# Layer 2's local filter as 32x32 products over 2x2 pixel phases, with partitions permuted by DMA

## The diff under test

The 5x5 filter and the pointwise step become one linear map. Pixels are split into 2x2 phases, so that a 5x5 filter touches 3x3 cells, and a block of 8 channels x 4 phases is 32 partitions; each of 9 hops is a 32x32 product, and 16 of them (4 row groups x 4 column groups) make a hop of a tile. GpSimd builds the weights. Channels come in by DMA from 128 channel partitions into cells (16 transfers of 64 KB for a tile), and the sums return in the same way. All pixel columns of layer 2 lie in phase order from its group norm on, and the update of x undoes it. VectorE evacuates the sums, and its taps, and those of ScalarE and GpSimd, are gone. The second source is now worked by groups of heads, both images together, and x is updated once for each source.

```diff
-        pwm = words(o, QKV_TILES * HALF).rearrange("p (t m) -> p t m", t=QKV_TILES); o += QKV_TILES * HALF
-        MATRIX_ORDER = [0, 1, 2, 3, 4, 5]
...
+        taps2 = words(o, QKV_TILES * 144).rearrange("p (t s f a) -> p t s f a", t=QKV_TILES, s=4, f=9); o += QKV_TILES * 144
+        mix2 = words(o, QKV_TILES * 32).rearrange("p (t s c) -> p t s c", t=QKV_TILES, s=4); o += QKV_TILES * 32
...
+        conv_w = [words(o + 1152 * j, 1152).rearrange("p (s f m) -> p s f m", s=4, f=9) for j in range(3)]; o += 3 * 1152
+        staged = [words(o + COLS * j, COLS) for j in range(4)]; o += 4 * COLS
+        cells = [words(o + COLS * j, COLS).rearrange("p (s q) -> p s q", s=4) for j in range(3)]; o += 3 * COLS
...
-        POOL_TILES = [1, 3]
-        DVE_TILES = [0, 2, 4, 5]
-        DVE_UNITS = [(t, b) for b in range(B) for t in DVE_TILES]
...
-        def filter_tap(eng, t, b, a):
-
-            wt = col("dw2_w", t * K5 + a)
-            if a == TENSOR_TAPS[b][t]:
-                return eng.tensor_scalar(filter_acc, tap_view(t, a, b), wt, None, ALU.mult)
-            dst = filter_acc
-            if a == K5 - 1:
-                dst = local[b][t].rearrange("p (y x) -> p y x", y=H)
-            return eng.scalar_tensor_tensor(dst, tap_view(t, a, b), wt, filter_acc, ALU.mult, ALU.add)
...
+            def shuffle_in(n):
+
+                sp.wait_ge(s_qf, CHUNKS * (n + 1))
+                if n >= 3:
+                    sp.wait_ge(s_conv, n - 2)
+                pixels = raw(n).rearrange("p (b a q) -> p b a q", b=B, a=PHASES)
+                for s in range(4):
+                    for a_ in range(PHASES):
+                        sp.dma_start(cells[n % 3][a_::4, s].rearrange("p (b q) -> p b q", b=B), pixels[s::4, :, a_, :]).then_inc(s_in[n], 16)
+
+            def shuffle_out(n):
+
+                t = CONV_ORDER[n]
+                if t == 0:
+                    sp.wait_ge(s_tr, TILES)
+                pixels = local(t).rearrange("p (b a q) -> p b a q", b=B, a=PHASES)
+                sums = evacuated_at(n).rearrange("p (g b q) -> p g b q", g=4, b=B)
+                for g_ in range(4):
+                    sp.wait_ge(s_cve, 4 * n + g_ + 1)
+                    for a_ in range(PHASES):
+                        sp.dma_start(pixels[QUARTER * g_:QUARTER * (g_ + 1), :, a_, :], sums[a_::4, g_]).then_inc(s_lo[n], 16)
+
+            shuffle_in(0)
+            shuffle_in(1)
+            shuffle_in(2)
+            shuffle_in(3)
+            shuffle_out(0)
+            sp.wait_ge(s_qkv, 24)
             sp.dma_start(pw3w, w["pw3_w"].rearrange("(k p) c -> p k c", p=P)).then_inc(s_w3, 16)
+            shuffle_in(4)
+            shuffle_out(1)
+            shuffle_in(5)
+            for n in range(2, QKV_TILES):
+                shuffle_out(n)
...
+            def qkv_chunks(lo, hi):
+
+                for i in range(lo, hi):
+                    n, c = divmod(i, CHUNKS)
+                    t = CONV_ORDER[n]
+                    if n == 0:
+                        pe.wait_ge(s_zc, 7 + c)
+                        pe.wait_ge(s_zca, 1 + c)
+                    if i >= 4:
+                        pe.wait_ge(s_qf, i - 3)
+                    for k in range(HALVES):
+                        m = pe.matmul(psum[:, QKV_BANKS[i % 4], :], qkvw[:, k, t * P:(t + 1) * P], z2[:, k, c * BANK:(c + 1) * BANK],
+                                      start=(k == 0), stop=(k == 1))
+                    m.then_inc(s_qkv, 1)
+
+            def conv_hops(n, lo, hi):
+
+                t = CONV_ORDER[n]
+                if lo == 0:
+                    pe.wait_ge(s_in[n], SHUFFLED)
+                    pe.wait_ge(s_cw, n + 1)
+                    if n >= 1:
+                        pe.wait_ge(s_cve, 4 * n)
+                for f in range(lo, hi):
+                    dy, dx = HOPS[f]
+                    ys, xs = ((max(0, -d), 16 - max(0, d)) for d in (dy, dx))
+                    for s in range(4):
+                        for g_ in range(4):
+                            rows = slice(QUARTER * g_, QUARTER * (g_ + 1))
+                            to = psum[QUARTER * s:QUARTER * (s + 1), CONV_BANKS[g_], :].rearrange("p (b y x) -> p b y x", b=B, y=16)
+                            at = cells[n % 3][rows, s].rearrange("p (b y x) -> p b y x", b=B, y=16)
+                            m = pe.matmul(to[:, :, ys[0]:ys[1], xs[0]:xs[1]], conv_w[n % 3][rows, s, f, :],
+                                          at[:, :, ys[0] + dy:ys[1] + dy, xs[0] + dx:xs[1] + dx],
+                                          start=(f == 0), stop=(f == 8))
+                if hi == 9:
+                    m.then_inc(s_conv, 1)
...
-            def local_set(i):
-
-                n = next(n for n in range(len(Y_UNITS)) if i < sets_before[n + 1])
-                (t, b), tap = Y_UNITS[n], i - sets_before[n]
-                if tap == 0:
-                    pe.wait_ge(s_pwm, MATRIX_ORDER.index(t) + 1)
-                    if n >= 2:
-                        pe.wait_ge(s_yqe, n - 1)
-                    elif n == 1:
-                        pe.wait_ge(s_trc, TILES)
-                if tap == REST_WITHIN[n]:
-                    local_rest(n - 1)
-                dy, dx = divmod(tap, 5)
-                for c, half, to in QUARTERS:
-                    rows, y0 = y_rows(half), dy + 16 * c
-                    pe.matmul(psum[y_rows(to), y_banks(n)[half], :], pwt[t][rows, tap, :], padq[rows, t, b, y0:y0 + 16, dx:dx + W],
-                              start=(tap == 0), stop=False)
...
+            qkv_chunks(0, 20)
+            conv_hops(0, 0, 9)
+            qkv_chunks(20, 24)
             pe.wait_ge(s_qf, 24)
+            pe.wait_ge(s_w2b, 96)
             for n in range(TILES):
                 key_value_step(n)
+                if n < 9:
+                    conv_hops(1, n, n + 1)
+                elif n == 9:
+                    denominators(0)
+                elif n >= 12:
+                    conv_hops(2, n - 12, n - 11)
                 if n >= 1:
                     key_value_product(n - 1)
             key_value_product(TILES - 1)
+            conv_hops(2, 4, 9)
             merge_projection(0)
             merge_projection(1)
+            pe.wait_ge(s_rc, 1)
+            spread_pair(0)
+            conv_hops(3, 0, 2)
+            pe.wait_ge(s_mgc, 2)
+            spread_pair(2)
+            conv_hops(3, 2, 4)
+            pe.wait_ge(s_att, 2)
+            spread_pair(4)
+            conv_hops(3, 4, 6)
+            pe.wait_ge(s_att, 4)
+            spread_pair(6)
+            conv_hops(3, 6, 9)
+            pe.wait_ge(s_att, 8)
+            for i in range(4):
+                project(0, i, (0, 1))
+            conv_hops(4, 0, 9)
+            pe.wait_ge(s_x_half, 4)
+            for i in (4, 5):
+                project(0, i, (0, 1))
+            conv_hops(5, 0, 9)
+            for i in (6, 7):
+                project(0, i, (0, 1))
+            pe.wait_ge(s_cve, 24)
+            pe.wait_ge(s_lo[0], SHUFFLED)
+            pe.wait_ge(s_lo[1], SHUFFLED)
             denominators(1)
+            pe.wait_ge(s_lo[2], SHUFFLED)
+            pe.wait_ge(s_lo[4], SHUFFLED)
+            pe.wait_ge(s_x_half, 8)
+            for n in range(TILES, TILES + 8):
                 key_value_step(n)
                 if n > TILES:
                     key_value_product(n - 1)
+            key_value_product(TILES + 7)
+            pe.wait_ge(s_rc, 2)
+            spread_pair(8)
             merge_projection(2)
+            pe.wait_ge(s_lo[3], SHUFFLED)
+            pe.wait_ge(s_lo[5], SHUFFLED)
+            for n in range(TILES + 8, 2 * TILES):
+                key_value_step(n)
+                if n == TILES + 9:
+                    pe.wait_ge(s_mgc, 3)
+                    spread_pair(10)
+                elif n == TILES + 11:
+                    pe.wait_ge(s_att, 10)
+                    spread_pair(12)
+                elif n == TILES + 13:
+                    pe.wait_ge(s_att, 12)
+                    spread_pair(14)
+                if n > TILES + 8:
+                    key_value_product(n - 1)
+            key_value_product(2 * TILES - 1)
+            pe.wait_ge(s_att, 14)
             for i in range(2):
+                project(1, i, (0,))
+            merge_projection(3)
+            for i in (2, 3):
+                project(1, i, (0,))
+            pe.wait_ge(s_att, 16)
             for i in (4, 5):
+                project(1, i, (0,))
             pe.wait_ge(s_mgc, 4)
+            for i in range(6):
+                project(1, i, (1,))
+            for i in (6, 7):
+                project(1, i, (0, 1))
+
+            pe.wait_ge(s_x_new, 17)
+            keep_clock(4, 4)
...
+            def evacuate_conv(n):
+                dve.wait_ge(s_conv, n + 1)
+                if n >= 4:
+                    dve.wait_ge(s_lo[n - 4], SHUFFLED)
+                for g_ in range(4):
+                    dst = evacuated_at(n)[:, g_ * BANK:(g_ + 1) * BANK]
+                    if CONV_ORDER[n] in (1, 3):
```

(255 more changed lines are left out.)

338 lines of the change are left out of this document (81 added, 257 removed).

## The program it belongs to

```python
qkv = jnp.einsum('bchw,oc->bohw', x, w_qkv)
y = lax.conv_general_dilated(qkv, w_dw, (1, 1), [(2, 2), (2, 2)], feature_group_count=w_dw.shape[0], dimension_numbers=dn)
y = lax.conv_general_dilated(y, w_pw, (1, 1), [(0, 0), (0, 0)], feature_group_count=w_pw.shape[0] // w_pw.shape[1], dimension_numbers=dn)
mqkv = jnp.concatenate([qkv, y], axis=1)
mqkv = mqkv.reshape(B, -1, 3 * DIM, N)
q = jax.nn.relu(mqkv[:, :, :DIM])
k = jax.nn.relu(mqkv[:, :, DIM:2 * DIM])
v = mqkv[:, :, 2 * DIM:]
v = jnp.pad(v, ((0, 0), (0, 0), (0, 1), (0, 0)), constant_values=1.0)
vk = jnp.einsum('bhdn,bhen->bhde', v, k)
out = jnp.einsum('bhde,bhen->bhdn', vk, q)
out = out[:, :, :-1] / (out[:, :, -1:] + ATT_EPS)
...
out = jnp.einsum('bchw,oc->bohw', out, w_proj)
...
```

## Baseline

| what | us |
|---|---|
| device time, median of 3 | 740.81 |
| profiled execution, span | 738.9 |
| PE busy | 671.7 (91%) |
| DVE busy | 556.9 (75%) |
| ACT busy | 330.2 (45%) |
| POOL busy | 342.7 (46%) |
| TensorE's part of the chain that ended last | 58% |
| VectorE's part of the chain | 27%, of it the taps of layer 2 in PSUM 13% |

### One profiled run, no edit

One profiled execution on the slowest core, in us unless ns is written; L12 is line 12 of the kernel. 1 busy time (PEld: TensorE's weight loads), 2 busy tenths in 40 slices (PEclk: granted clock), 3 DMA queues, 4 the chain that ended last, 5 costly groups with the idle time before them and its releaser, 6 DMA issues.

```text
span 738.9 us, 9166 instructions
## 1 busy us (share of the span) xinstructions
PE 671.7 (91%) x3578; PEld 370.0 (50%) x3578; DVE 556.9 (75%) x656; ACT 330.2 (45%) x488; POOL 342.7 (46%) x200
## 2 busy tenths in 40 slices
PE   3969998899999999999989989998799888988896
PEld 1655677789964644343126554444523333334432
DVE  5998989987749952644453234999999999993798
ACT  4815810002012411336641122699879858742362
POOL 6820019999923450020000005179998969920160
PEclk9989999999999999999999999999999999999998
DMA  6059400585005512375363002000000000000002
GB/s 202 1 83 141 64 0 1 79 126 137 1 1 188 200 57 114 122 256 196 125 229 127 1 1 90 0 1 1 1 1 1 2 1 0 1 1 1 15 1 114
DMA packets 37768, 49.53 MB, mean 67 GB/s; under 512 B 2644, under 2 KB 26004, under 8 KB 36396
## 3 DMA queue, kind: packets, MB, share of 16 engines
q1 hardware_dynamic: 37724, 48.94, 24.7%
HBM read 28.19 MB, written 10.49 MB: 52 GB/s over the span
## 4 chain that ended last, share of the span: by engine, by line
PE 58%; DVE 27%; POOL 8%; ACT 3%; issue 3%; DMA 1%; SPq 0%; DVEq 0%; POOLq 0%; ACTq 0%
DVE psum L438 13%; PE psum L875 6%; PE psum L963 5%; PE psum L1184 4%; PE psum L1212 4%; PE psum L1083 4%; PE psum L915 4%; POOL arena L2267 3%; PE psum L817 3%; PE psum L1068 2%; PE psum L761 2%; POOL arena L2281 2%; PE psum L790 2%; PE psum L1000 2%; PE psum L883 2%
## 5 line engine op out<-in xcount | busy, mean ns | idle before, releaser
L438 DVE SCALAR_TENSOR_TENSOR psum<-arena,psum 128x1024 f32<-128x1024 f32 x123 | 158.4, 1288 | 3.9
L2356 POOL TENSOR_TENSOR arena<-arena 128x1024 f32<-128x1024 f32 x76 | 151.2, 2027 | 11.1 <-ACT arena L2095 10.9
L875 PE MATMUL psum<-arena 128*128 128x128 f32 x800 | 92.8, 274 | 7.0 <-DVE arena L516 5.8
L2095 ACT ACTIVATE arena<-arena 128x1024 f32<-128x1024 f32 x80 | 92.0, 1182 | 8.3 <-POOL arena L2356 8.2
L516 DVE TENSOR_TENSOR arena<-arena,psum 128x2048 f32<-128x2048 f32 x37 | 82.0, 2280 | 15.6 <-PE psum L875 7.0
L875 PEld LDWEIGHTS psum<-arena 128*128 128x128 f32 x800 | 86.9, 140 | 13.3 <-DVE arena L516 10.7
L1184 PE MATMUL psum<-arena 64*64 64x512 f32 x648 | 80.5, 615 | 2.2 <-ACT arena L2137 1.8
L2315 POOL MEMSET arena<- 128x864 f32 x1 | 0.8, 832 | 110.2 <-DVE arena L1662 110.2
L2311 POOL TENSOR_SCALAR arena<-arena 128x512 f32<-128x512 f32 x16 | 16.3, 1024 | 74.5 <-DVE arena L1577 74.5
L516 POOL TENSOR_TENSOR arena<-arena 128x2048 f32<-128x2048 f32 x13 | 47.0, 3655 | 1.3 <-PE psum L875 1.2
L1184 PEld LDWEIGHTS psum<-arena 64*64 64x64 f32 x648 | 22.6, 134 | 47.0 <-issue 47.0
(11 more groups left out here) (257 smaller groups left out, 1233.5 us busy)
## 6 DMA issues: line engine op xcount, KB each, us to landing
arena<-fc_w_dram SPq DMA_DIRECT2D x10, 1024.0 KB, 6.9
bounce<-arena SPq DMA_DIRECT2D x32, 256.0 KB, 2.4
arena<-bounce SPq DMA_DIRECT2D x32, 256.0 KB, 4.8
arena<-arena SPq DMA_DIRECT2D x16, 480.0 KB
arena<-x_dram SPq DMA_DIRECT2D x4, 512.0 KB, 4.9
out_dram<-arena SPq DMA_DIRECT2D x3, 512.0 KB, 2.6
arena<-sp_w_dram SPq DMA_DIRECT2D x1, 1152.0 KB
arena<-arena SPq DMA_DIRECT2D x8, 140.0 KB
```

The costliest lines, as they stand in the source:

```text
L438: return eng.scalar_tensor_tensor(dst, tap_view(t, a, b), wt, filter_acc, ALU.mult, ALU.add)
L875: m = pe.matmul(psum[:, 4 * hf + xx // 4, xx % 4 * P:(xx % 4 + 1) * P], prods[n % NB][:, xx * P:(xx + 1) * P], ident, start=(first and xx ...
L2095: a.activation(tap_tmp(n).rearrange("p (y x) -> p y x", y=H), tap_view(t, tap, b), ACT.Copy, scale=col("dw2_w", t * K5 + tap)).then_inc(s_ ...
L2356: g.tensor_tensor(dst, dst, tap_tmp(n), ALU.add).then_inc(s_ta, 1)
```

## A guess before measuring

VectorE and TensorE bind together, so the prediction costed TensorE's list, work plus idle time, where the change acts: 210.9 - 93.1 + 50 + 29 = 197 us in place of 231.6, about 35 us less, giving 706 us, range 688 to 732.

## Measured

New time over old: 0.9242, so faster.

| what | before, us | after, us |
|---|---|---|
| device time, median | 741.11 | 685.41 (685.18 to 686.01, 4 runs) |
| profiled execution, span | 738.9 | 684.3 |
| PE busy | 671.7 (91%) | 632.5 (92%) |
| DVE busy | 556.9 (75%) | 403.0 (59%) |
| ACT busy | 330.2 (45%) | 212.8 (31%) |

The change is faster: ratio 0.9242, 95% interval [0.9225, 0.926], or 55.7 us less.

What follows compares the result with a forecast made beforehand.

Steps and rivals of the forecast that it cites:

- TensorE's idle time should grow by 8 us to about 29: Layer 2, 461 to 692.6 us: TensorE's 20.7 us of standing was kept and 8 us of new waits added.
- The 8 us added for new waits: Second pass over keys and values waits for ScalarE's copies; convolution, with one set of banks, waits for evacuations: 8 us.
- the groups cost about 50 us: Layer 2's new convolution: 54 groups of sixteen 32x32 products, all sixteen sharing the array, windows averaging about 470 columns.
- the rival of 756 us: Only eight of sixteen products overlap, so groups take 100 us, kernel about 756 us; slower given 0.10 overall.
- the moves take some 87 us of issue: The 192 new partition moves go through one queue, sized by bounce reads at 0.46 us each.
- the moves stay mostly under TensorE's work: Partition moves spread over the 197 us, mostly hidden under TensorE's work; only the last tile's return may show.
- VectorE's taps were worth only what TensorE's list allowed: Layer 2: taking taps off VectorE, ScalarE and GpSimd gains only what TensorE's list allows, TensorE busy 210.9 of 231.6 us.
- The removed 93 us: TensorE's list in layer 2 loses tap products (80.5 us) and pointwise rests (12.6 us).

## Looking back

### Why the prediction was too slow: TensorE's idle time was counted as its own

**The main cause of the outcome.** Of the 55.7 us, about 36 are TensorE's shorter list and about 20 the taps of the other engines, which had made TensorE wait. The tap products and pointwise rests took 80.5 + 12.6 = 93.1 us of TensorE, and the sixteen-way products that replace them take 56.5. The rest was measured apart: with nearly all taps of VectorE, ScalarE and GpSimd taken out of the kernel before, and TensorE's list untouched, it took 722.4 us in place of 742.7 (ratio 0.9731, 20 us less). Of these, 13.5 us are TensorE's idle time in layer 2 and 4.3 its busy time, mainly as its clock no longer falls to half behind waits (granted clock 1.00 in place of 0.99 and 0.98 in the two stretches of the layer). From there to 685.4 us are 37 us, and the list is 36.6 us shorter.

**The step that failed: "TensorE's idle time should grow by 8 us to about 29".** It fell to 4.2 us. The prediction carried the 20.7 us of idle time over as if they came with TensorE's own work, though the trace of before named who ended them: 7.0 us ScalarE's copies of the turned (transposed) keys and values before the key-value product, 3.4 us VectorE's reciprocals. Those copies take 0.6 us, but they stood in ScalarE's queue behind tap products of 1.18 us, part of which in turn waited for GpSimd's additions of 2.0 us, and the reciprocals stood behind VectorE's taps. Work that moves off an engine also takes away the waits of others behind it: with nearly all these taps taken out, TensorE's idle time fell from 20.7 to 7.2 us. Both VectorE's taps and those of the pair (ScalarE and GpSimd) had to go: against 742.7 us, the kernel took 736.8 without VectorE's alone and 740.9 without the pair's alone, as the waits for the other remained or grew (one wait for a reciprocal from 1.2 to 12.2 us).

The 8 us added for new waits, in the second pass over keys and values (those of the filtered channels) and for the evacuations of the convolution, did not come either. The convolution's products waited for no evacuation, and the second pass 0.7 us for ScalarE's copies. A line of the change lets the turned tiles of that pass alternate between two PSUM banks (`turned_bank`), where they had one before; the prediction's sum doesn't count it. With one bank put back, a step took 1.34 us in place of 0.89, TensorE's waits for the copies were 4.1 us, and the pass took 27.1 us in place of 23.2. So the 24.8 us between 29 and 4.2 are 13.5 that the taps forced, 8 that were added and did not come, and some 3 of other waits of the old order that went with it, which no run took apart. The miss of some 20 us in the time is these 24.8 less 5 us of busy time that was forecast too short (168 against 172.8).

**A term mis-sized: "the groups cost about 50 us".** They took 56.5. All sixteen products do run together, so the rival of 756 us, with only eight at once, fell: the first hop of a convolution (a hop is the sixteen products of one shift of the cells), 512 columns wide, passes its 32 records in 0.88 us, where a full-array product of two records takes 0.86. But the narrower hops don't shrink with their columns. Where hops follow each other without a break, those of 450 or 480 columns take 0.96 to 0.99 us from the third hop on, and their records start some 17 ns apart, where those of the first start 7 ns apart. Cut to 210 or 224 columns they take mostly 0.54 to 0.65 us, more than their columns' share of 0.88 and less than the uncut ones; what paces them wasn't found. The Trainium skill ("TensorE: Matmul & The Clock Gate", Part 3: Packing small matmuls — row/col tiling) has sixteen 32x32 matmuls start about 4 ns apart and finish 10.6 times as fast as one by one. The trace agrees that sixteen overlap, but has 7 ns in the first hop of an unbroken row and 17 in the later ones.

**Another: "the moves take some 87 us of issue".** They took 140, 0.73 us each and not the 0.46 of the reads of a bounce buffer that the forecast went by, which move four times as many bytes. That the moves stay mostly under TensorE's work held all the same: TensorE waited 2.5 us for one. But little room is left: from 577.4 to 598.6 us the chain that ended last runs to 70% through the moves (issue 41%, landing 28%), though TensorE is busy 18.4 of these 21.2 us. When all hops but the first of each convolution lost about half their columns (one run), TensorE's work in layer 2 fell by 14.9 us and the time only by 2, with VectorE 12.9 us in wait for a move and TensorE 8.4 us in wait for VectorE. So the two mis-sized terms lay partly side by side, and by this run a faster convolution alone would have gained little.

**What held.** VectorE's taps were worth only what TensorE's list allowed: with nearly all taps of the other engines gone, TensorE was busy 206.6 of 213.8 us and the kernel at 722. The removed 93 us were as read.

### What to carry to other kernels

Before an idle time is carried over into a forecast, ask of each wait whom it waited for and what stood ahead of that in the other engine's queue: if the change takes that away, the wait goes with it. Where two engines are both late, taking the load off one shows little, as the other's waits remain or grow; test them together before either is called harmless. Where the other engine waits for a third, follow that queue too. Read also the small lines of a long diff that share out banks and buffers, as one changed line here was worth 3.9 us in its stage.

### What the runs showed of the hardware

- Sixteen 32x32 fp32 products share the array: 32 records in 0.88 us at 512 columns. Later hops of an unbroken row took 0.96 to 0.99 us at 450 or 480 columns and mostly 0.54 to 0.65 at 210 or 224, so the time isn't in proportion to columns.
- An SBUF to SBUF move of 64 KB, 32 partitions wide, held the issuing queue 0.73 us on the average (typically 0.6, single ones up to 1.87), longer than a bounce read of 256 KB (0.46 us).
- In the kernel after TensorE stood 2.5 us for a move, and from 600 to 603 us its granted clock is 0.50, that is 1.2 GHz in place of 2.4. Its groups of four transposes took 1.06 us there, later 0.60. So that wait cost more than its own length. In the kernel before without the pair's taps, the clock was 0.51 from 544.5 to 552 us, behind a wait of 12.2.
